# Value products in groups of four tiles, a new order of the side work in cross attention, and a lighter value bias in self attention

### Which function is being tuned?

```python
x = layernorm(x + self_attention(x))          # causal, one head of 128 channels
x = layernorm(x + cross_attention(x, ctx))    # 16 heads of 8 channels
x = layernorm(x + feed_forward(x))            # gated, hidden size 512

# cross attention, for one sequence: q (16, 56, 8), k and v (16, 1500, 8)
scores = einsum('bhtd,bhsd->bhts', q, k) + bias     # relative position bias
weights = softmax(scores, axis=-1)
attn = einsum('bhts,bhsd->bhtd', weights, v)
out = attn @ wo

# self attention
qkv = x @ w_attn + b_attn
out = softmax(q @ k.T / sqrt(128) + mask) @ v @ w_proj + b_proj
```

### What was edited?

The value products come in groups of four tiles, in steps 1, 5 and 9, and the ring of exponentials has six places in place of four. The maximum products are spread unevenly over the steps (`MANY`), and each is reduced in its own step. The steps of the keys, values, denominators, reciprocals and normalised sums move. In self attention the value bias is added at the copy of the attention's output, and the values are copied by ScalarE without a bias, in place of a sum on VectorE. The second context, the value weights and the selectors are loaded earlier, and most of the query rows of a batch are stacked behind the first part of its keys in place of the last.

```diff
-E_RING = 4
+E_RING = 6
+VT = 4
...
-        bqk, bv, bproj, mask = sb("bqk", [C, 2]), sb("bv", [T, C]), sb("bproj", [TT, C]), sb("mask", [T, T])
+        bqk, bv, bproj, mask = sb("bqk", [C, 2]), sb("bv", [C, 1]), sb("bproj", [TT, C]), sb("mask", [T, T])
...
-            sp.dma_start(bv[:, :], d["b_v"].broadcast_to([T, C])).then_inc(s_in, 16)
+            sp.dma_start(bv[:, :], d["b_v"].rearrange("o c -> c o")).then_inc(s_in, 16)
...
+            sp.dma_start(m.ctxt[:, 1, :], d["ctxT"][C:2 * C, :]).then_inc(m.s_ctx[1], 16)
+            sp.dma_start(m.wv[:, :], d["wv"]).then_inc(m.s_w, 16)
+            for i in range(2):
+                sp.dma_start(m.sel[:, i, :], d["sel"][i]).then_inc(m.s_w, 16)
...
-            sp.dma_start(m.ctxt[:, 1, :], d["ctxT"][C:2 * C, :]).then_inc(m.s_ctx[1], 16)
-            sp.dma_start(m.wv[:, :], d["wv"]).then_inc(m.s_w, 16)
-            for i in range(2):
-                sp.dma_start(m.sel[:, i, :], d["sel"][i]).then_inc(m.s_w, 16)
...
+                    act.wait_ge(s_v, g + 1)
+                    nc.scalar.copy(v[:, g, :, :], ps[0:T, 2:4, :].rearrange("p a (b c) -> p (a b) c", b=4)).then_inc(s_ve, 1)
...
-                    nc.scalar.copy(at[:, g, :], ps[:, 6, 0:GT]).then_inc(s_oe, 1)
+                    nc.scalar.activation(at[:, g, :], ps[:, 6, 0:GT], ACT.Identity, bias=bv[:, 0:1]).then_inc(s_oe, 1)
...
-            for g, st in schedule((2, 1, 4, 0, "x1", 6)):
+            for g, st in schedule((2, 1, 4, "x1", 6)):
...
-                if st == 0:
-                    dve.wait_ge(s_v, g + 1)
-                    nc.vector.tensor_tensor(v[:, g, :, :], ps[0:T, 2:4, :].rearrange("p a (b c) -> p (a b) c", b=4),
-                                            bv[:, :].unsqueeze(1).broadcast_to([T, GB, C]), ALU.add).then_inc(s_ve, 1)
...
-        PROJECT = {(B - 1, 2): 0, (B - 1, 4): 1, (B, 1): 2}
-        PAIRED = ST // 2
+        PROJECT = {(B - 1, 2): 0, (B - 1, 6): 1, (B, 1): 2}
+        QUADS = ST // VT
         NMT = M0 + 1
-        MISC = {8: ("v", 0, 2), NMT: ("nmt", 0, 1), 10: ("v", 1, 2), 0: ("k", 0, 3), 1: ("v", 2, 1),
-                3: ("k", 1, 3), 5: ("k", 2, 3), 7: ("den", 0, -1)}
-        LATE, AT_ONCE = (1, 3, 5), (0, 2)
-        NM, REC_A, REC_B, XH = M0 - 1, 8, 9, 11
+        MISC = {0: ("k", 0, 3), 2: ("v", 2, 1), 3: ("den", 0, -1), 4: ("k", 1, 3), 7: ("k", 2, 3),
+                NMT: ("nmt", 0, 1), 10: ("v", 0, 2), 11: ("v", 1, 2)}
+        LATE, AT_ONCE = (7,), (3, 4)
+        MANY = {8: 2, 9: 1, 10: 3, 11: 2, 0: 3, 1: 1, 2: 3, 3: 3, 4: 2, 5: 1, 6: 2, 7: 1}
+        NM, REC_A, REC_B, XH = M0 - 1, 4, 5, 9
 
         def max_items(g, u, j):
 
-            for i in range(2):
-                lag, n = (1, 2 * (j + ST - M0) + i) if j < M0 else (2, 2 * (j - M0) + i)
+            lag = 1 if j < M0 else 2
+            first = sum(MANY[(M0 + i) % ST] for i in range((j - M0) % ST))
+            for n in range(first, first + MANY[j]):
                 if live(g, u + lag):
                     yield lag, n, n // PAIRS, n % PAIRS
-
-        def max_order(g, u, j):
-
-            items = list(max_items(g, u, j))
-            if j == ST - 1:
-                return items[:1]
-            if j == 0:
-                return [(lag - 1, n, c, p) for lag, n, c, p in list(max_items(g, u - 1, ST - 1))[1:]] + items
-            return items
-
-        def reduce_order(g, u, j):
-
-            if j == 0:
-                return max_order(g, u, 0)[:-1]
-            return (max_order(g, u, 0)[-1:] if j == 1 else []) + max_order(g, u, j)
...
-            if (u, j) == (FIRST + 1, 2):
+            if (u, j) == (FIRST + 1, 3):
...
-            def value_pair(g, u, t):
+            def value_tiles(g, u, t):
 
                 n = batch(g, u)
-                wait(pe, s_ex, 2 * (n * ST + t + 2))
...
-                for j in (t, t + 1):
...
+                for j in range(t, t + VT):
...
-                for j in (t, t + 1):
+                for j in range(t, t + VT):
...
-                    chunks = max_order(g, u, j)
+                    chunks = list(max_items(g, u, j))
                     if chunks:
...
-                    pv = (g, u - 1, ST - 2) if j == 1 else (g, u, j - 3)
-                    if j % 2 and live(g, pv[1]):
-                        value_pair(*pv)
+                    pv = (g, u - 1, ST - VT) if j == 1 else (g, u, j - VT - 1)
+                    if j % VT == 1 and live(g, pv[1]):
+                        value_tiles(*pv)
...
-                    if (u, j) == (B - 1, 6):
+                    if (u, j) == (B - 1, 7):
...
-                    for lag, n, c, p in reduce_order(g, u, j):
+                    for lag, n, c, p in max_items(g, u, j):
...
-                        wait(act, s_pv, b * PAIRED + j // 2 - 1)
+                        if b * ST + j >= E_RING:
+                            act.wait_ge(s_pv, (b * ST + j - E_RING) // VT + 1)
...
-                        act.wait_ge(s_pv, b * PAIRED)
+                        act.wait_ge(s_pv, b * QUADS)
...
                     for part in range(3):
                         sp.wait_ge(s_kw[part], 16 * (u + 3 - SA_K))
                         stack_k(sp, d, m, u + 2, m.s_kl[(u + 2) % RING], part)
-                    stack_q(sp, d, m, b + 2, u + 2, s_q[(u + 2) % RING], range(1, SLOTS))
+                        if part == 0:
+                            stack_q(sp, d, m, b + 2, u + 2, s_q[(u + 2) % RING], range(1, SLOTS))
```

More of the change, by code:

```diff
@@ L885, in max_chunk @@
                 max_scores(nc, m, max_ps[:, n % MAX_BANKS, :], r, c, p).then_inc(s_mx, 1)
-            def value_pair(g, u, t):
+            def value_tiles(g, u, t):
                 n = batch(g, u)
-                wait(pe, s_ex, 2 * (n * ST + t + 2))
+                wait(pe, s_ex, 2 * (n * ST + t + VT))
                 if t == 0:
```

### Where does the old version spend its time?

One profiled execution on the slowest core, in us unless ns is written; L12 is line 12 of the kernel. 1 busy time (PEld: TensorE's weight loads), 2 busy tenths in 40 slices (PEclk: granted clock), 3 DMA queues, 4 the chain that ended last, 5 costly groups with the idle time before them and its releaser, 6 DMA issues.

```text
span 972.5 us, 26041 instructions
## 1 busy us (share of the span) xinstructions
PE 920.7 (95%) x10410; PEld 645.6 (66%) x10410; DVE 721.1 (74%) x1705; ACT 607.7 (62%) x1359; POOL 354.0 (36%) x317
## 2 busy tenths in 40 slices
PE   6777799999999999999999999999999998999996
PEld 3554477777777777777777777777777777555564
DVE  5657778888888888888888888888888995600023
ACT  2322477777777777777777777777777666622232
POOL 8200545554444445545555444445544200000000
PEclk9866999999999999999999999999999999999999
DMA  8738677666667777776666667777676503000001
GB/s 211 260 82 169 164 223 214 187 199 183 183 202 213 197 201 205 197 207 199 192 200 183 184 189 210 200 206 206 194 201 190 152 3 123 1 1 0 1 10 28
DMA packets 56324, 154.96 MB, mean 159 GB/s; under 512 B 23234, under 2 KB 35322, under 8 KB 53114
## 3 DMA queue, kind: packets, MB, share of 16 engines
q1 hardware_dynamic: 55820, 152.44, 55.2%
q10 hardware_dynamic: 384, 0.86, 0.3%
HBM read 110.03 MB, written 42.63 MB: 157 GB/s over the span
## 4 chain that ended last, share of the span: by engine, by line
PE 56%; DVE 30%; issue 2%; DMA 1%; ACT 1%; SPq 1%; DVEq 0%; ACTq 0%
PE ps L113 12%; DVE near_out L120 12%; PE ps L604 10%; PE ps L897 10%; PE ps L867 9%; PE ps L944 5%; DVE rec L1012 3%; PE ps L949 3%; DVE ps L978 3%; DVE cmax L123 3%; PE ps L906 3%; DVE rec L1014 2%; PE ps L598 2%; DVE xh L1019 1%; DVE rec L990 1%
## 5 line engine op out<-in xcount | busy, mean ns | idle before, releaser
L1077 ACT ACTIVATE e_sb<-ps 128x448 f32<-128x448 f32 (+1 forms) x768 | 380.5, 560 | 143.0 <-PE ps L867 95.0
L123 DVE TENSOR_REDUCE cmax<-ps 112x1 f32<-112x512 f32 x512 | 328.1, 682 | 82.4 <-PE ps L113 82.4
L113 PE MATMUL ps<-kst,qst 111*112 111x512 bf16 (+1 forms) x768 | 265.4, 390 | 8.2 <-PEq L132 2.8
L867 PEld LDWEIGHTS ps<-qst,kst 114*128 114x128 bf16 (+1 forms) x3072 | 190.3, 100 | 90.4 <-issue 47.5
L867 PE MATMUL ps<-qst,kst 114*128 114x112 bf16 (+1 forms) x3072 | 223.5, 213 | 4.7 <-ACT e_sb L1077 4.5
L120 DVE CUSTOM_DVE_ANT_0 near_out<-ps,near_nat 112x476 bf16<-112x476 f32 x256 | 154.5, 632 | 4.2 <-PE ps L113 4.2
L897 PE MATMUL ps<-e_sb,vals 128*32 128x168 f32 (+1 forms) x3072 | 149.4, 312 | 0.0
L1143 POOL TENSOR_TENSOR x_own<-x_sb,own 128x280 f32<-128x280 f32 x32 | 21.0, 656 | 328.3 <-ACT x_sb L1089 328.3
L1129 POOL TENSOR_TENSOR kpart<-k_left,kpart 128x500 bf16<-128x500 f32 x90 | 102.4, 1137 | 67.2 <-ACT k_left L1053 59.6
L113 PEld LDWEIGHTS ps<-kst,qst 111*112 111x112 bf16 x768 | 86.9, 130 | 55.5 <-issue 26.1
L897 PEld LDWEIGHTS ps<-e_sb,vals 128*32 128x32 f32 (+1 forms) x3072 | 80.2, 109 | 46.6 <-issue 39.6
(11 more groups left out here) (125 smaller groups left out, 916.1 us busy)
## 6 DMA issues: line engine op xcount, KB each, us to landing
kst<-kparts SPq DMA_DIRECT2D x192, 375.0 KB, 6.9
kparts<-kpart SPq DMA_DIRECT2D x90, 375.0 KB, 3.1
ctxt<-in_ctxT SPq DMA_DIRECT2D x31, 750.0 KB, 7.9
qst<-qslots SPq DMA_DIRECT2D x192, 28.0 KB, 7.2
qslots<-qst SPq DMA_DIRECT2D x4, 672.0 KB, 10.5
kparts<-kst SPq DMA_DIRECT2D x6, 375.0 KB, 3.3
qslots<-kst SPq DMA_DIRECT2D x24, 56.0 KB, 4.1
kst<-in_h SPq DMA_DIRECT2D x1, 1024.0 KB, 5.6
```

What stands on the lines that cost most here:

```text
L113: return nc.tensor.matmul(dst[0:TT, 0:hi - lo], m.qst[0:M_ROW, r, p, :], m.kst[0:M_ROW, r, p, lo:hi], start=True, stop=True)
L123: return nc.vector.tensor_reduce(m.cmax[:, r, c, p:p + 1], src[0:TT, 0:BOUND[c + 1] - BOUND[c]], AX.X, ALU.max)
L867: mm = nc.tensor.matmul(st_ps[0:K, w % ST_BANKS, p * TT:(p + 1) * TT], m.kst[0:AUG, u % RING, 4 * h + p, j * P:j * P + K], m.qst[0:AUG, u ...
L1077: nc.scalar.activation(e_sb[0:K, j % E_RING, h * HALF:(h + 1) * HALF], st_ps[0:K, w % ST_BANKS, 0:HALF], ACT.Exp).then_inc(s_ex, 1)
```

### How fast was the old version?

| | before |
|---|---|
| median of three runs | 977.25 us (975.54 to 978.44) |
| the profiled execution's own time | 974.32 us |
| its span in the trace | 972.5 us |
| TensorE products (PE) busy | 920.7 us, 95% |
| VectorE (DVE) busy | 721.1 us, 74% |
| ScalarE (ACT) busy | 607.7 us, 62% |
| GpSimd (POOL) busy | 354.0 us, 36% |
| chain that ended last | PE 56%, DVE 30% |

### What happened to the run time?

Run time went down by 3.4%.

The changed kernel takes 942.99 us (median of 4 runs, 941.38 to 946.26) against 976.39 us before: a ratio of 0.966, 95% interval 0.963 to 0.970. The forecast was 945 us.

The account below looks back on a forecast made before the run. VectorE bounds some 10 us of each 22.5 us batch, TensorE the other 12. Needing about 20.9 and 19.6 us after, a batch takes 21.45 us: 31 us in 30 batches, perhaps 1 us ahead; 945 us, range 928 to 968.

Parts of the forecast that it names:

- A batch of 21.45 us, 31 us in 30 batches: Cross attention loop: with imperfect overlap a batch falls from 22.5 to 21.45 us, a gain of 1.05 us each.
- TensorE needs 21.4 us of the 22.5, and the groups save 0.5 us: Per batch, TensorE's product lengths sum to 21.4 us; three groups for six pairs save 0.5 us, leaving about 20.9 us.
- The change spreads both loads: In a batch, steps with four value tiles get one maximum, light steps two or three; reciprocals leave the bias-sum stretch.
- VectorE runs at most 1.4 us ahead or behind, which three banks hold: Summed step by step, VectorE stays within about 1.4 us of TensorE; three banks at about 0.6 us each hold that.
- the long group starves VectorE, 986 us: Value group of 1.8 us starves VectorE and ScalarE; saving gone, a batch grows 0.3 us; chance of slower 0.15.
- One microsecond ahead of the loop, the last batches hardly change: Copies moved to ScalarE and sooner loads save perhaps 1 us once; last batches and feed forward hardly change.

### Why was the prediction right about the time, and where its steps failed?

**The main cause.** The time fell from 976.4 to 943.0 us because a batch of the loop fell from 22.5 to 21.3 us, and it did so because groups of four value tiles came together with a spread of the other work that is fitted to them. Three groups in place of six pairs leave TensorE about 0.9 us less to do in a batch, as summed below, and the spread puts TensorE's and VectorE's long and short stretches together, so that the saving shows and about 0.3 us of waiting goes as well. With that fit TensorE hardly waits: it is booked for all of the 21.3 us, and the chain that ended last is 84% TensorE and 5% VectorE, against 56% and 30%. Neither half does it: the groups with the old order took 1002.1 us, the new order with pairs 1003.4 us, both 2.8% slower than the kernel before. With both, and nothing else of the change, it took 948.6 us. Of the loss of the new order with pairs, up to 0.9 us a batch is one VectorE product that lasts longer beside work of GpSimd, as told in the last section; how much of the loss would stay without it is not shown.

**"A batch of 21.45 us, 31 us in 30 batches": right in size.** It was 21.3 us, 31.8 us in the 27 batches that the copies of the sums mark off.

**"TensorE needs 21.4 us of the 22.5, and the groups save 0.5 us": mis-sized on both sides, in a way that cancelled.** The sum took all maximum products at 0.22 us and so left out that the one behind each pair takes 0.35 us, and then took off a saving for these slower products that it had never counted. With them the six pairs cost 6 x 1.03 = 6.2 us and the need was 22.2 us, so only about 0.3 us of a batch was waiting, not 1.1. Three groups cost 3 x (1.28 + 0.38 + 0.10) = 5.3 us: the saving is 0.9 us, and TensorE now needs all of the 21.3 us, where the prediction had 20.9 us and 0.55 us of imperfect overlap. That the two errors left a batch within 0.15 us of the forecast is luck. These needs are summed from lengths on the chain, not measured apart. The saving is one of entries into the value products from other work, and of returns: with each group written as two pairs in a row the time stayed at 940.9 us, and the second run of wide products took 0.57 us where the first took 0.71 us. The score tile behind a group takes 0.50 us in place of 0.40, while behind a key projection, float32 as well but over the whole array, it takes 0.40 us. The Trainium skill, TensorEngine Tiling (Array Packing), section Key Properties, says that a change of the tiling mode drains TensorE; by that rule a group in strips of 32 columns pays once going in and once coming out, and the trace agrees, at 0.14 and 0.10 us.

**"The change spreads both loads": right, but the two were not separate gains.** The prediction added a saving of the groups to a gain of the order. The saving shows only where VectorE and ScalarE let TensorE go on at once; groups with the old order lost 27 us although TensorE had the same 0.9 us less to do, and the new order with pairs lost 28 us.

**"VectorE runs at most 1.4 us ahead or behind, which three banks hold": not a test that tells a good order from a bad one.** With two maxima in every step a sum of this kind gives at most about 1.5 us, which is an estimate from lengths on the chain, and the kernel took 984.4 us, 41 us more. The sum left out a point at which VectorE has to be done altogether: the row maxima of the next batch, which the group of step 9 waits for. With two more reductions of 0.69 us between the start of step 5's group and that of step 9's, that stretch lasted 6.92 in place of 5.56 us, and the other stretches were the same.

**The way to the other side, "the long group starves VectorE, 986 us": real, but answered by the order.** With the groups alone it came, at 1002.1 us: while TensorE was full for 8.03 us between steps 5 and 9, VectorE had 5.84 us of work, and from step 9 on VectorE set the time, with 7.73 of 8.07 us. The changed kernel has one maximum in a step with a group and most side work out of it, and VectorE starves for 0.7 us a batch, less than the 2.8 us of before.

**"One microsecond ahead of the loop, the last batches hardly change": too small.** The first copy of sums starts 3.4 us sooner, and with the self attention, the loads and the stacking of query rows put back the kernel took 948.6 us, some 6 us more than the changed kernel. In that run the first copy starts 4.1 us later than in the changed kernel. Part of the rest is the stacking, which the prediction did not price: with the old one TensorE waited 6.8 us in six places for query rows. How the time ahead of the loop divides between bias, copies and loads was not tried apart. The last four batches lost 1.8 us; why stays open.

### What carries over to other kernels?

When several engines share a loop through few buffers, sum their work stretch by stretch between the points at which one has to wait for another, not over the whole period. Here a stretch lasted at least as long as its busier engine worked, and longer where one engine first had to wait for the other, so work has to be moved until the long stretches fall together. Judge a larger grouping and its order as one change, since either alone may lose what both together win. And price a switch between kinds of TensorE work by what stands in front of and behind the run, not by the run.

### What did the runs show of the hardware that was not expected?

The product of two SBUF operands on VectorE in the normalisation (280 elements a row) took 0.44 us before, each time. Moved to step 9 it takes 1.02 us in the changed kernel and 1.33 us in the changed kernel with pairs:

```profile
L990 DVE TENSOR_TENSOR rec<-x_own,rec x32: 443/444/451, 156.9 to 828.6; 128x280 f32<-128x280 f32 x32
```

```profile
L977 DVE TENSOR_TENSOR rec<-x_own,rec x32: 419/1018/1024, 147.5 to 795.0; 128x280 f32<-128x280 f32 x32
...
552.04 1.16 POOL L1117 TENSOR_TENSOR kpart<-k_left,kpart 128x500 bf16<-128x500 f32 x1 [1.82 <-ACT k_left L1040]
552.48 1.02 DVE L977 TENSOR_TENSOR rec<-x_own,rec 128x280 f32<-128x280 f32 x1
```

The first line is of the kernel before, the others of the changed one, with the timeline at one of them: it now starts 0.44 us into a key subtraction on GpSimd and ends 0.3 us after that, which is 0.6 us of the changed kernel's VectorE time in each batch. It ends there whenever it starts: with pairs it starts 0.13 us into the subtraction and takes 1.33 us, with two maxima in every step it starts 0.70 us into it and takes 0.76 us, and in each case it ends 0.30 to 0.32 us behind the subtraction. In the kernel before GpSimd stands idle at that time. In the changed kernel TensorE stays booked meanwhile, so nothing shows it to cost time; with pairs it lies on the chain that ended last. The Trainium skill, SBUF — State Buffer, section SBUF: two separate sides, says that a VectorE operation with two SBUF inputs and a GpSimd operation that reads SBUF hold a shared pair of ports one after the other; the trace agrees, with 1.02 us and 1.33 us in place of 0.44 us. No run moved GpSimd's work away and left all else as it was.
